# ScalarE copies turned head sums at the opening of their place, ahead of that place's exponentials

## The chip, the cores and the metric

The kernel runs on one core of one Trainium2 chip. The metric is the device time of one execution in microseconds (us), the median of several runs. The engines are TensorE (PE; its weight loads are listed as PEld), VectorE (DVE), ScalarE (ACT), GpSimd (POOL) and SyncE (SP), which here only issues transfers. Each engine works through its own list of instructions in order, and semaphores tie the lists together.

## The reference

Two batches of 1024 tokens of width 256 are normalised, then an attention and a quantised feed-forward network are both added to the input:

```python
xn = _layernorm(x, axis=-1)
x = x + _L0_attn_ref(xn, ...) + _L0_ffn_ref(xn, ...)
# attention, 16 query heads, 4 key heads, T = 1024, causal:
q = concat([q_nope, rope(q_rope)]); k = concat([k_nope, rope(k_rope)])
attn = softmax(mask(einsum('bhqd,bhkd->bhqk', q, k) * scale))
out = einsum('bhqk,bhkd->bhqd', attn, vh).reshape(Bx, Tx, H * V_D) @ W_o
# feed-forward: int8 matmul (256 -> 1024), gelu, int8 matmul (1024 -> 256)
```

## The kernel before, in words

After a stage that prepares weights, keys and latents, a loop runs over `n` = 0 to 31, one step for one query head of one batch; step 32 only finishes. A step has six places `j` = 0 to 5, and in place `j` the unit `UNITS[j]` of query tiles is worked on: `((7,), (3,), (6,), (5, 1), (2,), (0, 4))`, a tile `i` being 128 queries by `(i + 1) * 128` keys. All five engines walk the same steps and places, each with its own list, written out by hand:

- PE, in place `j`: `scores(n, j)` (the scores of the unit into PSUM); `values` of one or two units of head `n - 1`; then the extra work that `misc_of(n)` puts at this place. `scores(n, j)` may only start when the unit three places earlier has been read out for the last time (`lo_done`), because they share PSUM banks. `first_values(n - 1)` in place 5 waits for `low(n, 2)`, and so do the scores of place 5. The first scores of the next step wait for `low(n, 3)`, and for POOL's `q_lo` of that head (`qlo_done`).
- DVE, in place `j`: `maxima(n, j)` (L869), then `low(n, j - 1)` (L877), in place 0 the first part of `normalise` (L890, L894), then the extras.
- ACT, in place `j`: `exponentials(n, j)`: for each tile one exponential into `p_src` (L679) and one in place in PSUM (L685), which `low` subtracts from; then the extras. `exponentials` waits for `maxima`; `low` waits for `exponentials`.
- POOL: `rotate(n + 1)` and `split_query(n + 1)`, six operations in a row that end with `q_lo` (L491), and `keys_low` (L457) where new keys are due.
- SP: `turn_unit(n, u)`: nine transposing transfers `pt <- p_src` in a step (L369, L375), each behind `hi_done` or `lo_done` of its unit, and between them loads of query weights and keys.

The extras with which this document is concerned are the turns. In every odd step from 3 to 31, fifteen steps, the sums of two heads are turned by PE (`turn_pair`, L1267, four transposes into bank 6 or 7; `k` = 1 at the end of place 0, `k` = 0 at the end of place 2), copied by ACT as `o_hi` (`turn_high`, L667) and split by DVE as `o_lo` (`turn_low`, L901), which waits for that copy (`o_hi_done`). Other extras are `query` (places 1 and 4 in nearly every step: PE multiplies, ACT copies to `q_raw`, POOL rotates), `out` (steps with `n % 4` of 1 and 2: PE multiplies the turned sums by the output weights, DVE adds to `acc`), and `ka`, `kb` (keys, in steps 0, 2, 7, 8, 11 and 12: in place 5 DVE sums, ACT copies in `keys_high`, POOL does `keys_low`). Two further turns, after the loop, are not touched.

Of the kernel before, what the change touches and what calls it, by code (L numbers as in the profile page):

```python
# [42 lines left out]
REP = H // HKV  # L43
# [43 lines left out]
def misc_of(n):  # L87

    r, usual = n % REP, []
    if n + 2 < LAST:  # L90
        usual += [(2, "query", 0), (5, "query", 1)] if n == 1 else [(1, "query", 0), (4, "query", 1)]
    if n < LAST:
        if r in (1, 3) and n >= 3:
            usual += [(0, "turn", 1), (2, "turn", 0)]
        if r == 1 and n > REP:
            usual += [(3, "out", 2), (5, "out", 3)]
        if r == 2 and n > REP:
            usual += [(2, "out", 0), (5, "out", 1)]
    return sorted(usual + EXTRA.get(n, []), key=lambda x: x[0])
# [8 lines left out]
def misc_index(n, kind, k):  # L108

    return MISC_BASE + MISC_AT[n, kind, k]  # L110
# [7 lines left out]
def build(nc, x, w_kv_down, w_k_nope, w_k_rope, w_v, w_q_down, w_q_nope, w_q_rope, w_o, w1, b1, w2, b2,  # L118
          cos_rows, sin_rows, out):
    with ExitStack() as ctx:  # L120
# [49 lines left out]
        def misc_bank(idx):  # L170
            return bank[BANK_OF[idx]]
# [253 lines left out]
        def _(pool):  # L425
# [89 lines left out]
            for n in range(LAST):  # L515
                if n + 1 < LAST:
                    rotate(n + 1, misc_index(n - 1, "query", 1) if n else 3)
                    split_query(n + 1)
                for _, kind, k in misc_of(n):
                    if kind == "kb":  # L520
                        keys_low(k)
                if n == 1:
                    weight_integers(0, w1_sb, w1q, INNER // P, "w1q_done")
                    weight_integers(1, w2_sb, w2q, D // P, "w2q_done")
# [19 lines left out]
        def _(act):  # L544
# [57 lines left out]
            def keys_high(n):  # L602
                i = n % 2 if n < 2 else 0
                if n >= 2:
                    act.wait_ge(kr_stored[0], 16 * (n - 1))
                act.wait_ge(S["kr_sum"], n + 1)
                act.activation(k_split[i][:, 0, :], kt_a[i][:, :], ACT.Copy).then_inc(S["kr_hi"], 1)

            def query(n, s, idx, k):
                act.wait_ge(S["misc_full"], idx + 1)  # L610
                if k == 0 and n is not None:
                    act.wait_ge(S["qlo_done"], n - 1)
                act.activation(q_raw[s % 2][:, k * CH:(k + 1) * CH], misc_bank(idx), ACT.Copy, scale=SCALE)\  # L613
                   .then_inc(misc_used(idx), 1)
# [6 lines left out]
            def turned_integers(kind, k, idx):  # L621
                act.wait_ge(S["misc_full"], idx + 1)
                if kind == "x":
                    ins = act.activation(qx_t[:, k % 2, k // 2 * CH:(k // 2 + 1) * CH], misc_bank(idx), ACT.Copy, bias=-MAGIC)  # L624
                elif k < 2:
                    ins = act.activation(w1_t[:, k, :], misc_bank(idx).bitcast(BF16), ACT.Copy)
                else:
                    ins = act.activation(w2_t[:, 4 * (k - 2):4 * (k - 1), :],
                                         misc_bank(idx).bitcast(BF16).rearrange("p (t n) -> p t n", n=D), ACT.Copy)
                ins.then_inc(misc_used(idx), 1)  # L630
# [25 lines left out]
            def wvo_high(k):  # L656
                act.wait_ge(S["wvo_psum"], k + 1)
                act.activation(wvo_hi[:, 2 * k:2 * k + 2, :], bank[WVO_BANKS[k]].rearrange("p (h n) -> p h n", n=D),
                               ACT.Copy, scale=sm["kpow"]).then_inc(S["wvo_hi_done"], 1)

            def latents_high(k, src):
                act.activation(kv_tok[:, 8 * k:8 * k + 8, 0:LAT], src.rearrange("p (t l) -> p t l", l=LAT), ACT.Copy)\
                   .then_inc(S["kvt_hi"], 1)

            def turn_high(pair, k, idx):
                act.wait_ge(S["misc_full"], idx + 1)
                act.activation(o_hi[pair][:, k * CH:(k + 1) * CH], misc_bank(idx), ACT.Copy).then_inc(S["o_hi_done"], 1)  # L667

            def exponentials(n, u):

                at = 0
                if n == 0 and u == 0:
                    act.wait_ge(S["wqr_lo"], 2 * HKV)
                act.wait_ge(S["max_done"], NT * n + LAST_OF[u])
                if n:
                    act.wait_ge(p_in[u], TURNED[u] * n)
                for i in UNITS[u]:
                    w, nb = (i + 1) * P, sm["mcol"][:, NT * (n % 2) + i:NT * (n % 2) + i + 1]
                    ins = act.activation(p_src[u][:, 0, at:at + w], psum[:, COLS[i]:COLS[i] + w], ACT.Exp, bias=nb)  # L679
                    at += w  # L680
                ins.then_inc(S["hi_done"], 1)
                for i in UNITS[u]:
                    w, nb = (i + 1) * P, sm["mcol"][:, NT * (n % 2) + i:NT * (n % 2) + i + 1]
                    ps = psum[:, COLS[i]:COLS[i] + w]
                    ins = act.activation(ps, ps, ACT.Exp, bias=nb)  # L685
                ins.then_inc(S["exp_done"], 1)

            for n in range(LAST + 1):
                s = n % STEPS
                for j in range(NS):  # L690
                    if n < LAST:
                        exponentials(n, j)
                    if n == 0 and j < 4:
                        wvo_high(j)
                    if n == 0 and j == 4:
                        act.wait_ge(S["kvt_psum"], 1)
                        latents_high(0, bank[5])
                    for slot, kind, k in misc_of(n):
                        if slot != j:
                            continue  # L700
                        idx = misc_index(n, kind, k)
                        if kind == "query":
                            query(n + 2, s + 2, idx, k)
                        elif kind in ("w", "x"):
                            turned_integers(kind, k, idx)
                        elif kind == "turn":
                            turn_high(1 if s % REP == 1 else 0, k, idx)
                        elif kind == "kb":
                            keys_high(k)
                        elif kind == "kv":  # L710
                            act.wait_ge(S["misc_full"], idx + 1)
                            latents_high(1, misc_bank(idx))
# [741 lines left out]
```

## Time and profile before

| what | before |
|---|---|
| median of 3 runs | 709.09 us (708.5 to 709.28) |
| the profiled execution, first to last instruction | 704.9 us |
| between that span and the median | 4.2 us |
| PE busy | 622.8 us (88%) |
| DVE busy | 534.4 us (76%) |
| POOL busy | 477.0 us (68%) |
| ACT busy | 460.4 us (65%) |
| copies `o_hi` (L667) | 32, of them 30 in the loop |

The profile is one execution of the program. An engine is busy while it executes; while it waits for a semaphore it is idle, and the views name what ended an idle stretch. Instructions of one engine overlap a little at their ends, so starts are the better clock.

### The profile page before, as it was taken

The page shows a single profiled execution, that of the slowest core. Times are in us where ns is not written, and L with a number is a line of the kernel's source. Part 1 is how long each engine was busy: PE and PEld are TensorE (multiplying, and loading weights), DVE is VectorE, ACT ScalarE, POOL GpSimd, SP SyncE. Part 2 cuts the span into 40 slices and gives each one's busy share as a digit, 9 for nine tenths or more (in the row PEclk, how much of TensorE's full clock was granted, in tenths as well). Part 3 has the DMA queues.
Part 4 walks back from the last instruction along what each step waited for, and adds up shares of the span by engine and source line. Part 5 has one row for each costly group of instructions (what it writes and reads, how often), then busy time and mean ns, then how long its engine had stood idle before and what let it go on. Part 6 is the DMA issues. An engine that isn't in the chain of part 4 may idle for free.

```text
span 704.9 us, 15757 instructions
## 1 busy us (share of the span) xinstructions
PE 622.8 (88%) x6279; PEld 486.1 (69%) x6282; DVE 534.4 (76%) x822; ACT 460.4 (65%) x715; POOL 477.0 (68%) x256
## 2 busy tenths in 40 slices
PE   7989888768989989998998998999899989985956
PEld 5666566557867678776876786778678867774635
DVE  6734889965667968786877777878778777875896
ACT  3465755666766757675768767767687677764754
POOL 2478499955577687768877777877797878710226
PEclk9687999999999999999999999999999999997979
DMA  9773975688898998999989998999799879796003
GB/s 260 255 236 125 225 153 95 109 156 169 206 165 150 159 166 162 147 163 186 181 137 157 156 149 150 165 178 168 131 165 157 151 132 162 134 153 106 9 1 119
DMA packets 323607, 108.32 MB, mean 154 GB/s; under 512 B 305808, under 2 KB 314576, under 8 KB 323408
## 3 DMA queue, kind: packets, MB, share of 16 engines
q1 hardware_dynamic: 322752, 106.74, 79.6%
q8 instruction: 50, 0.82, 0.5%
q10 hardware_dynamic: 784, 0.59, 0.3%
q14 instruction: 21, 0.17, 0.1%
HBM read 21.30 MB, written 10.49 MB: 45 GB/s over the span
## 4 chain that ended last, share of the span: by engine, by line
PE 40%; DVE 27%; ACT 11%; issue 10%; DMA 6%; POOL 5%; SPq 1%; POOLq 0%; DVEq 0%; ACTq 0%
PE psum L1066 37%; DVE small L869 10%; DVE p_src L877 6%; ACT psum L685 5%; DMA pt<-p_src 4%; ACT p_src L679 2%; DMA acc<-in_L_attn_x 2%; DVE o_lo L901 2%; DVE hid L1046 1%; ACT o_hi L667 1%; DVE small L1015 1%; POOL res L540 1%; DVE acc L768 1%; DVE acc L907 1%; PE psum L1267 1%
## 5 line engine op out<-in xcount | busy, mean ns | idle before, releaser
L679 ACT ACTIVATE p_src<-psum,small 128x1024 f16<-128x1024 f32 (+7 forms) x256 | 183.3, 742 | 177.9 <-DVE small L869 177.8
L869 DVE TENSOR_REDUCE small<-psum 128x1 f32<-128x1024 f32 (+7 forms) x256 | 186.3, 748 | 35.0 <-PE psum L1066 34.6
L877 DVE TENSOR_TENSOR p_src<-psum,p_src 128x1024 f16<-128x1024 f32 (+2 forms) x192 | 182.3, 949 | 33.0 <-ACT psum L685 32.5
L685 ACT ACTIVATE psum<-psum,small 128x1024 f32<-128x1024 f32 (+7 forms) x256 | 178.0, 718 | 0.0
L1066 PE MATMUL psum<-k_hi,q_hi 128*128 128x512 f32 (+2 forms) x384 | 159.2, 415 | 20.5 <-DVE p_src L877 10.1
L1066 PE MATMUL psum<-kv_tok,pt 128*128 128x65 f16 (+1 forms) x3456 | 144.3, 197 | 30.6 <-DVE p_src L877 16.7
L1066 PEld LDWEIGHTS psum<-kv_tok,pt 128*128 128x128 f16 x3456 | 121.4, 99 | 71.0 <-issue 35.3
L473 POOL TENSOR_TENSOR q_swap<-q_raw,sin_sb 32x1024 f32<-32x1024 f32 x32 | 75.8, 2370 | 97.7 <-ACT q_raw L613 97.1
L1066 PE MATMUL psum<-k_hi,q_lo 128*128 128x512 f32 (+2 forms) x384 | 133.8, 348 | 0.0
L1066 PE MATMUL psum<-k_lo,q_hi 128*128 128x512 f32 (+2 forms) x384 | 133.3, 347 | 0.0
L1066 PEld LDWEIGHTS psum<-k_hi,q_hi 128*128 128x128 f32 x384 | 75.6, 197 | 29.3 <-issue 12.7
L1066 PEld LDWEIGHTS psum<-k_hi,q_lo 128*128 128x128 f32 x384 | 73.8, 192 | 7.2
L479 POOL TENSOR_TENSOR q_raw<-q_raw,cos_sb 64x1024 f32<-64x1024 f32 x32 | 76.6, 2394 | 2.5
L482 POOL TENSOR_TENSOR q_raw<-q_raw,q_swap 64x1024 f32<-64x1024 f32 x32 | 76.3, 2386 | 2.5
L491 POOL TENSOR_TENSOR q_lo<-q_raw,q_hi 128x1024 fp32r<-128x1024 f32 x32 | 76.3, 2383 | 2.6
L476 POOL TENSOR_TENSOR q_swap<-q_raw,sin_sb 32x1024 f32<-32x1024 f32 x32 | 76.1, 2379 | 2.5
L1066 PEld LDWEIGHTS psum<-k_lo,q_hi 128*128 128x128 f32 x384 | 74.6, 194 | 1.2
L901 DVE TENSOR_TENSOR o_lo<-psum,o_hi 128x512 fp32r<-128x512 f32 x32 | 22.1, 691 | 49.3 <-ACT o_hi L667 49.2
L1066 PE MATMUL psum<-cmask,ident 128*128 128x128 bf16 x256 | 58.4, 228 | 1.1 <-DVE p_src L877 1.1
L1066 PE MATMUL psum<-qc_hi,wq 128*128 128x512 f32 x120 | 53.1, 443 | 2.1 <-ACT ffn_t L624 1.8
L1066 PEld LDWEIGHTS psum<-cmask,ident 128*128 128x128 bf16 x256 | 24.7, 96 | 37.7 <-issue 34.9
L613 ACT ACTIVATE q_raw<-psum 128x512 f32<-128x512 f32 x64 | 39.3, 615 | 5.3 <-PE psum L1066 5.2
(160 smaller groups left out, 924.4 us busy)
## 6 DMA issues: line engine op xcount, KB each, us to landing
pt<-p_src SPq DMA_TRANSPOSE x288, 3.5
wq_split<-w_split SPq DMA_DIRECT2D x4, 1024.0 KB, 5.0
k_rotated<-k_split SPq DMA_DIRECT2D x8, 512.0 KB, 3.4
wq<-wq_split SPq DMA_DIRECT2D x16, 256.0 KB, 4.0
acc<-in_L_attn_x SPq DMA_DIRECT2D x4, 512.0 KB, 7.7
ffn_t<-in_L_attn_W_o SPq DMA_DIRECT2D x1, 2048.0 KB, 19.4
k_hi<-k_rotated SPq DMA_DIRECT2D x8, 256.0 KB, 4.4
k_lo<-k_rotated SPq DMA_DIRECT2D x8, 256.0 KB, 4.9
```

What stands on the lines that cost most here:

```text
L473: pool.tensor_tensor(q_swap[0:HR, :], raw[HR:ROPE, :], sin_sb[HR:ROPE, :], ALU.mult)\
L476: pool.tensor_tensor(q_swap[HR:ROPE, :], raw[0:HR, :], sin_sb[0:HR, :], ALU.mult)\
L479: pool.tensor_tensor(raw[0:ROPE, :], raw[0:ROPE, :], cos_sb[0:ROPE, :], ALU.mult)\
L482: pool.tensor_tensor(raw[0:ROPE, :], raw[0:ROPE, :], q_swap[:, :], ALU.add).then_inc(S["pool_step"], 1)
L491: pool.tensor_tensor(q_lo[n % 2][:, :], q_raw[n % 2][:, :], q_hi[n % 2][:, :], ALU.subtract)\
L613: act.activation(q_raw[s % 2][:, k * CH:(k + 1) * CH], misc_bank(idx), ACT.Copy, scale=SCALE)\
L679: ins = act.activation(p_src[u][:, 0, at:at + w], psum[:, COLS[i]:COLS[i] + w], ACT.Exp, bias=nb)
L685: ins = act.activation(ps, ps, ACT.Exp, bias=nb)
L869: dve.tensor_reduce(sm["mcol"][:, NT * (n % 2) + i:NT * (n % 2) + i + 1], psum[:, COLS[i]:COLS[i] + (i + 1) * P], AX.X, ALU.max, negate=True)\
L877: dve.tensor_tensor(p_src[u][:, 1, :], psum[:, o:o + WIDE[u]], p_src[u][:, 0, :], ALU.subtract)\
L901: dve.tensor_tensor(o_lo[pair][:, c], misc_bank(idx), o_hi[pair][:, c], ALU.subtract).then_inc(misc_used(idx), 1)
L1066: ins = pe.matmul(dst, lhs, rhs, start=start, stop=stop, skip_group_check=True)
```

## The change

In ACT's loop, the copy of a turn is issued ahead of the exponentials of its place in place of behind them. Nothing else moves: PE still turns at the end of its place 0 and 2, and DVE still splits at the end of its own.

```diff
             for n in range(LAST + 1):
                 s = n % STEPS
                 for j in range(NS):
+                    for slot, kind, k in misc_of(n):
+                        if kind == "turn" and slot == j:
+                            turn_high(1 if s % REP == 1 else 0, k, misc_index(n, kind, k))
                     if n < LAST:
                         exponentials(n, j)
                     if n == 0 and j < 4:
...
                             query(n + 2, s + 2, idx, k)
                         elif kind in ("w", "x"):
                             turned_integers(kind, k, idx)
-                        elif kind == "turn":
-                            turn_high(1 if s % REP == 1 else 0, k, idx)
                         elif kind == "kb":
                             keys_high(k)
```

## Rows read from the trace of the kernel before

**Rows 1.** The page's first part: busy us, share, instructions.

```profile
PE 622.8 (88%) x6279; PEld 486.1 (69%) x6282; DVE 534.4 (76%) x822; ACT 460.4 (65%) x715; POOL 477.0 (68%) x256
```

**Rows 2.** Waits of DVE: us in total, times, longest us.

```profile
DVE o_lo L901 <- ACT o_hi L667: 49.2, 30, 1.9
```

**Rows 3.** Stretches, steps 18 to 21: length, busy us (instructions) by engine, PEclk, DMA, GB/s.

```profile
406.80:422.90 16.10, 16.10 (x188) 13.35 (x187) 12.20 (x19) 11.46 (x18) 11.88 (x7) 1.00 0.91 154
422.96:440.66 17.70, 14.84 (x173) 11.50 (x171) 13.29 (x22) 12.52 (x20) 12.82 (x6) 1.00 0.88 150
440.66:455.25 14.59, 13.65 (x162) 10.69 (x163) 12.00 (x18) 11.39 (x19) 12.94 (x6) 1.00 1.02 163
455.25:473.90 18.65, 17.39 (x194) 14.42 (x195) 14.31 (x22) 12.54 (x21) 13.26 (x7) 1.00 0.94 177
```

**Rows 4.** Timeline of PE, step 19: start us, us, instruction, [idle before <-releaser].

```profile
430.88 0.63 PE L1267 MATMUL psum<-identf,o_norm 128*128 128x128 f32 x4
...
433.18 0.28 PE L1066 MATMUL psum<-k_hi,q_lo 128*128 128x256 f32 x1
...
437.88 0.27 PE L1066 MATMUL psum<-kv_tok,pt 128*128 128x65 f16 x3 [1.79 <-DVE p_src L877]
...
440.66 0.47 PE L1066 MATMUL psum<-k_hi,q_hi 128*128 128x512 f32 x1 [1.04 <-DVE p_src L877]
```

**Rows 5.** Timeline of PE, step 21, place 1.

```profile
460.67 0.81 PE L1066 MATMUL psum<-kv_tok,pt 128*128 128x65 f16 x21 [1.26 <-DMA pt<-p_src]
```

**Rows 6.** Timeline of ACT, step 19, place 0.

```profile
426.43 1.11 ACT L679 ACTIVATE p_src<-psum,small 128x1024 f16<-128x1024 f32 x1 [0.22 <-DVE small L869]
...
428.44 0.60 ACT L667 ACTIVATE o_hi<-psum 128x512 fp32r<-128x512 f32 x1
```

**Rows 7.** Timeline of DVE, step 19.

```profile
429.07 0.69 DVE L901 TENSOR_TENSOR o_lo<-psum,o_hi 128x512 fp32r<-128x512 f32 x1 [1.48 <-ACT o_hi L667]
...
430.27 1.21 DVE L877 TENSOR_TENSOR p_src<-psum,p_src 128x1024 f16<-128x1024 f32 x1
...
434.94 0.69 DVE L901 TENSOR_TENSOR o_lo<-psum,o_hi 128x512 fp32r<-128x512 f32 x1 [1.86 <-ACT o_hi L667]
435.55 1.28 DVE L869 TENSOR_REDUCE small<-psum 128x1 f32<-128x768 f32 x2
```

**Rows 8.** Stretches from the first scores to the turn's end, steps 13 and 19.

```profile
320.44:325.35 4.91, 4.91 (x49) 4.01 (x50) 2.87 (x5) 2.03 (x3) 3.25 (x2) 0.65 1.15 159
422.96:426.23 3.27, 3.27 (x51) 2.62 (x50) 3.27 (x6) 1.97 (x4) 3.19 (x2) 1.00 0.83 157
```

**Rows 9.** Timeline of SP, step 19, units 0 to 2.

```profile
430.23 8.85 SPq L375 DMA_TRANSPOSE pt<-p_src  x6
```

**Rows 10.** Instructions on `pt`, 405 to 475: shortest/median/longest ns.

```profile
L375 SPq DMA_TRANSPOSE pt<-p_src x25: 1222/1269/2240, 404.0 to 472.2; - x25
```

**Rows 11.** Timeline of PE, DVE, POOL and PE, step 11 to the start of 13.

```profile
294.05 0.28 PE L1066 MATMUL psum<-k_hi,q_lo 128*128 128x256 f32 x1
...
296.41 1.28 DVE L869 TENSOR_REDUCE small<-psum 128x1 f32<-128x768 f32 x2
...
305.76 1.29 POOL L457 TENSOR_TENSOR k_split<-kt_a,k_split 128x512 fp32r<-128x512 f32 x1 [8.72 <-ACT k_split L607]
...
320.44 0.50 PE L1066 MATMUL psum<-k_hi,q_hi 128*128 128x512 f32 x1 [2.90 <-POOL q_lo L491]
```

**Rows 12.** Timeline of PE and DVE, step 31, place 3.

```profile
632.95 0.28 PE L1066 MATMUL psum<-k_hi,q_lo 128*128 128x256 f32 x1
...
635.32 1.28 DVE L869 TENSOR_REDUCE small<-psum 128x1 f32<-128x768 f32 x2
```

**Rows 13.** Timeline of SP, step 3, and of PE, start of step 4.

```profile
148.98 0.59 SPq L332 DMA_DIRECT2D k_lo<-k_rotated  x1
...
153.55 0.47 PE L1066 MATMUL psum<-k_hi,q_hi 128*128 128x512 f32 x1 [2.41 <-issue]
```

**Rows 14.** The page's transfers: issuer, count, KB each, us to landing.

```profile
k_lo<-k_rotated SPq DMA_DIRECT2D x8, 256.0 KB, 4.9
```

## The prediction

> **What bounds the kernel now.** I read the page's busy times first: PE is busy for 88% of the span and no other engine for more than 76% [rows 1]. That is an average, so the second view was the waits. There the longest wait of DVE in the loop is for exactly the copy that the change moves: `o_lo` waits for `o_hi` 30 times, 49.2 us in all, 1.64 us each [rows 2]. Whether that wait costs anything shows only in the stretches, one for each step [rows 3]. Four steps make a period of 67.04 us, and they differ:
>
> - `n % 4` = 2 (step 18): PE is busy for all of 16.10 us. Nothing else matters there.
> - `n % 4` = 3 (step 19, a turn step): 17.70 us, PE busy for 14.84. The idle 2.86 us stand in two places of PE's timeline, 1.79 us before `first_values` and 1.04 us before the next step's first scores, both until a `low` of DVE [rows 4]. This step runs at the pace of ACT and DVE.
> - `n % 4` = 0 (step 20): 14.59 us, PE busy for 13.65, and it has no turns.
> - `n % 4` = 1 (step 21, the other kind of turn step): 18.65 us, PE busy for 17.39. The missing 1.26 us are one wait for a transposing transfer [rows 5], not for DVE.
>
> So the wait of 1.64 us is on the path in the steps 3, 7, 11, ..., 31, eight of the fifteen, and covered by PE's own work in the other seven. What it is worth must be followed in one step.
>
> **The change, walked through step 19.** Nothing is added or removed: 30 copies of 0.60 us change places with two or more exponentials. Before, ACT begins the exponentials of place 0 at 426.43 and the copy at 428.44 [rows 6]; DVE splits from 429.07, after 1.48 us of idling, and so `low(19, 0)` starts only at 430.27 [rows 7].
>
> After, the copy waits for PE's turn, which ends at 426.23 [rows 8]; it then runs to about 426.85, and the exponentials of place 0 start there, 0.42 us late. They take 428.44 - 426.43 = 2.0 us and end at about 428.9. DVE, whose idling began at 429.07 - 1.48 = 427.6, splits to 428.2, takes the next maxima (0.6 us, by the distance from 429.07 + 0.6 to 430.27) and starts `low(19, 0)` at about 428.95, 1.3 us sooner.
>
> In place 2 PE's turn ends at 430.88 + 0.63 = 431.5 [rows 4], the copy at about 432.1. By then DVE has done its maxima and `low` of the places before, so it splits at 432.1 and is free at 432.75, where it was free at 435.55 [rows 7]. What is late next is PE: the scores of place 3 end at 433.18 + 0.28 = 433.46 [rows 4], and only then can the maxima of place 3 start. They started at 435.55. **The gain of the step is 435.55 - 433.46 = 2.1 us**, the smaller of the two stalls' sum (1.48 + 1.86 = 3.34) and what PE leaves. From there to the next step the order is unchanged, maxima, exponentials, `low(19, 3)`, next scores, 440.66 - 435.55 = 5.1 us, and PE, which loses its 1.79 us of idling, is there in time.
>
> Behind the waiting copy on ACT stand that place's exponentials and the query copies. The exponentials' delay of 0.4 to 0.6 us would reach PE through `low(19, 0)`, which the scores of place 3 need; these start after the turn's end at 431.5, and `low(19, 0)` ends at about 430.1. There are 1.4 us to spare. The moved instructions issue no transfers, and ACT's list has none in the loop. SP's list is passed by nothing, but it must follow: its six transposes of units 0 to 2 start at 430.23 [rows 9], and one issue takes 1.27 us [rows 10], so the sixth can go at 430.23 + 5 x 1.27 = 436.6 and unit 3 at about 437.9, against a `low(19, 3)` that would end at about 438.4. SP just keeps up.
>
> The terms, us gained:
>
> - Steps 15, 19, 23 and 27 (the timeline of 19 stands for all four): 4 x 2.1 = 8.4. Bounds: 0.9 (SP falls behind) to 2.8 each (all of PE's idle time).
> - Steps 7 and 11, which also make keys. Two steps later PE stands idle for 2.90 us until POOL's `q_lo` [rows 11] (step 9 is like it). POOL ran without a break from 305.76, when ACT's copy of the keys released it, to `q_lo`; that copy comes at the end of the DVE and ACT order of step 11. There the maxima of place 3 start at 296.41 and could at 294.05 + 0.28 = 294.33 [rows 11]: 2.1 us sooner, passed on by POOL. 2 x 2.1 = 4.2. Bounds: 0 (if POOL or the keys' store is held elsewhere) to 2.9 each.
> - Step 31, no queries behind it, PE light: the maxima of place 3 start at 635.32; their scores end at 632.95 + 0.28 = 633.23 [rows 12]. That alone gives 2.1. Without queries PE is early in this step and these scores start behind `low(31, 0)`, which gains 1.3 us as in step 19; an estimate of 1.0 of it reaches them, 3.1 in all. The rest, transposes and feed-forward, hangs on DVE and moves along. Bounds: 1.5 to 3.3.
> - Step 3: the next step's scores begin at 153.55, about when `k_lo`, issued at 148.98 [rows 13] with 4.9 us to landing [rows 14], must have arrived. SP is the pace there, so 0.6, between 0 and the 2.1 of the others.
> - Steps 5, 9, ..., 29: 0. PE is the pace; the exponentials come later and the `low` sooner, both inside slack. In 9 and 13 the slow clock (below) makes the copy wait about 1.3 us longer, still with the scores of place 3 behind it. Bounds: -0.3 to +0.3 each.
> - Steps 17, 21 and 25 wait for transfers already [rows 5], and DMA is busy for 0.88 to 1.02 of each step [rows 3]. Closer packing lengthens that wait: -0.5 each, -1.5, between 0 and -2.1 each.
>
> Sum: 8.4 + 4.2 + 3.1 + 0.6 - 1.5 = 14.8. The span of 704.9 becomes 690.1; with the 4.2 us outside the span, as in the runs before, **694 us** against 709.09.
>
> One gain I leave out of the sum. The same work, first scores to end of the turn, takes 4.91 us in step 13, behind the idle 2.90 us, at a granted clock of 0.65 (part of it at 1.2 GHz), and 3.27 us at 1.00, all 2.4 GHz, in step 19 [rows 8]. If the shorter idle time kept the clock up, steps 9 and 13 would give 1.6 us each more. No row says that it would.
>
> **Rivals.**
>
> *Handed back to SP and the transfers.* For it: DMA at 0.93 on average over the period, the four shares weighted by their lengths [rows 3], the wait of 1.26 us [rows 5], an SP that keeps up by half a microsecond. Against it: the average still leaves room for 4 us in a period, and the change takes 2.1. If steps 15, 19, 23 and 27 give 0.9 each, the three waits grow by 1 us each and only one key step pays, 3.6 + 2.1 + 3.1 - 3 = 5.8: 703 us.
>
> *No gain, PE is the pace.* For it: 88% busy [rows 1] and step 18 without a gap. Against it: the idle 2.86 us of step 19 [rows 3]. If those gaps were filled by something else that ends when `low` does now, the time is 709. The Trainium skill ("Perfetto Trace Analysis", Identifying the Most-Contended Engine) says to take the engine with the highest occupancy as the bottleneck and to work on that one first, but also that the matmul share is a poor measure. By its first half this edit, which takes nothing from PE, is worth nothing, 709 us; the trace agrees for step 18 and not for step 19.
>
> *Slower: ACT stands behind PE.* The copy now waits at the head of ACT's list for PE, and everything behind it waits too. If the delay of the exponentials, 0.6 us for the copy alone, went through to the next step in all 30 places, that is 18 us: 727. It decides where `low(n, 0)` ends after PE could start the scores of place 3, that is where the 1.4 us of step 19 are gone. Step 13 comes nearer: its turn ends 4.91 us behind its first scores against 3.27 in step 19 [rows 8].
>
> **How the numbers follow.** A difference of 0.2%, 1.4 us, is about what a measurement of this kernel can tell. My forecast (a gain of 9 to 23 us) has 0.70, the transfers' rival 0.16, no gain 0.07, slower 0.07. Faster is 0.70 + 0.16 = 0.86. The forecast's own range is 686 to 700: its upper end is a gain of 9.0, with 1.2 in each of the steps 15 to 27, 2.1 from one key step and 2.1 in step 31; its lower end is the upper bounds together, 4 x 2.8 + 2 x 2.9 + 3.3 + 2.1 = 22.4. Taking in most of the transfers' rival, 686 to 702 leaves out about 2 in 10.
>
> **What would show it.** The waits: `o_lo` for `o_hi` should fall from 49.2 us to under 20, with what is left in place 2 of the steps where PE's turn is late. PE's 1.79 us before `first_values` in steps 15, 19, 23 and 27 should be gone and their length be about 15.6 us; steps 18 and 20 should keep 16.1 and 14.6. PE's wait for `q_lo` at steps 9 and 13 should be shorter, and those steps begin 2 us sooner after step 7 and 11. I am wrong if the steps 15, 19, 23 and 27 keep 17 us or more (SP or DMA), if steps 17, 21 and 25 grow by more than 1 us, or if ACT shows waits for PE before `o_hi` that DVE's `low` inherits.

## The result, and the profile after

The changed kernel takes 689.17 us in the median of 4 runs (687.82 to 692.66), the kernel before 709.18 us (708.5 to 711.04) beside it. The ratio is 0.9739 (95% interval 0.9708 to 0.9771): 18.5 us less by the ratio, 20.0 by the medians. Forecast were 694 us and a gain of 15. A second set of four runs of the same kernel, told of below, gave 0.9747 (0.9693 to 0.9801).

The profiled execution has a span of 690.7 us and was itself the slowest of the four, 692.66 us. The waits first: us in total, times, longest. The kernel before:

```profile
DVE small L869 <- PE psum L1066: 34.6, 39, 2.9
ACT p_src L679 <- DVE small L869: 177.8, 134, 7.2
```

The changed kernel (its lines are numbered up to one higher):

```profile
DVE small L870 <- PE psum L1067: 54.0, 67, 3.8
...
DVE o_lo L902 <- ACT o_hi L667: 3.1, 16, 0.5
```

```profile
ACT p_src L679 <- DVE small L870: 134.8, 96, 7.2
ACT o_hi L667 <- PE psum L1268: 24.9, 19, 3.7
```

The 49.2 us of [rows 2] have become 3.1. DVE's maxima now wait 54.0 us for PE's scores, 19.4 more than before, and ACT waits 24.9 us for PE's turns, which it never did before the loop's end; ACT's waits for the maxima have fallen by 43.0. A wait has thus moved onto ACT, and the step lengths tell whether it costs anything. Here are the stretches of steps 18 to 21, with the columns of [rows 3]:

```profile
403.16:419.32 16.16, 16.16 (x189) 13.41 (x187) 11.87 (x18) 11.30 (x18) 11.42 (x7) 1.00 0.94 162
419.32:434.68 15.36, 14.42 (x173) 11.48 (x171) 13.49 (x22) 12.43 (x20) 12.84 (x6) 1.00 0.92 162
434.68:449.45 14.77, 13.78 (x162) 10.71 (x163) 11.99 (x18) 11.39 (x19) 12.94 (x6) 1.00 1.14 175
449.45:468.21 18.76, 17.42 (x195) 14.46 (x196) 15.72 (x25) 12.73 (x22) 14.56 (x7) 1.00 0.94 171
```

Step 19 has gone from 17.70 to 15.36 us, the others have kept their lengths within 0.2 (the stretches of steps 18 and 21 in [rows 3] end 0.06 and 0.03 us short of the next step's first scores). PE's idle time in step 19 has fallen from 2.86 to 0.94 us. Step 19 on ACT and DVE shows how, beside [rows 6] and [rows 7]:

```profile
422.63 0.60 ACT L667 ACTIVATE o_hi<-psum 128x512 fp32r<-128x512 f32 x1
423.12 1.11 ACT L679 ACTIVATE p_src<-psum,small 128x1024 f16<-128x1024 f32 x1
...
427.91 0.60 ACT L667 ACTIVATE o_hi<-psum 128x512 fp32r<-128x512 f32 x1 [0.98 <-PE psum L1268]
```

```profile
423.87 0.68 DVE L902 TENSOR_TENSOR o_lo<-psum,o_hi 128x512 fp32r<-128x512 f32 x1
...
425.24 1.22 DVE L878 TENSOR_TENSOR p_src<-psum,p_src 128x1024 f16<-128x1024 f32 x1
...
428.54 0.69 DVE L902 TENSOR_TENSOR o_lo<-psum,o_hi 128x512 fp32r<-128x512 f32 x1 [0.16 <-ACT o_hi L667]
429.56 1.29 DVE L870 TENSOR_REDUCE small<-psum 128x1 f32<-128x768 f32 x2 [0.33 <-PE psum L1067]
```

The place 2 copy now waits 0.98 us for PE's turn, DVE loses 0.16 us behind it, and the maxima of place 3 wait 0.33 us for PE. They start 429.56 - 419.32 = 10.24 us into the step; before it was 435.55 - 422.96 = 12.59. That is the whole gain of the step, 2.35 us by these starts and 2.34 by its length.

Ahead of the loop this execution lost 5 us which the change has no part in. The stretch from the start to the first scores, in the kernel before, here, and in the second profile of the changed kernel:

```profile
0.00:63.23 63.23, 56.58 (x260) 41.52 (x260) 36.74 (x94) 29.62 (x59) 32.41 (x37) 0.83 0.73 226
```

```profile
0.00:68.18 68.18, 58.45 (x261) 43.57 (x261) 36.95 (x94) 29.83 (x59) 31.80 (x37) 0.80 0.69 209
```

```profile
0.00:62.96 62.96, 54.92 (x261) 40.70 (x261) 36.75 (x94) 29.64 (x59) 32.42 (x37) 0.86 0.75 227
```

The seventh column is the granted clock, a mean over times at 1.2 and at 2.4 GHz. So the difference of the two spans, 704.9 - 690.7 = 14.2 us, is too small by about these 5 us, and the second profile's, 704.9 - 686.4 = 18.5, is a fair one. I use its step lengths below.

### The profile page after: what moved, and what is told of

It is laid out like the page before. It is cut to its first block, busy times and chain, and to the rows that moved or that the text cites. A ratio compares the mean times of both kernels' runs of the same rounds, so it can differ in the third digit from the quotient of the medians.

```text
span 690.7 us, 15760 instructions
## 1 busy us (share of the span) xinstructions
PE 620.6 (90%) x6282; PEld 487.2 (71%) x6282; DVE 539.2 (78%) x822; ACT 459.3 (66%) x715; POOL 476.7 (69%) x256
## 4 chain that ended last, share of the span: by engine, by line
PE 61%; DVE 18%; ACT 6%; POOL 5%; issue 5%; DMA 4%; SPq 0%; POOLq 0%; DVEq 0%; ACTq 0%
PE psum L1067 57%; DVE small L870 5%; DVE p_src L878 4%; DMA pt<-p_src 3%; ACT psum L685 2%; PE psum L1268 2%; ACT p_src L679 2%; DVE hid L1047 2%; DVE small L1016 1%; DMA acc<-in_L_attn_x 1%; POOL res L540 1%; DVE acc L769 1%; POOL q_raw L482 1%; POOL q_swap L473 1%; POOL q_swap L476 1%
## 5 line engine op out<-in xcount | busy, mean ns | idle before, releaser
L878 DVE TENSOR_TENSOR p_src<-psum,p_src 128x1024 f16<-128x1024 f32 (+2 forms) x192 | 182.5, 951 | 35.6 <-ACT psum L685 34.5
L534 POOL TENSOR_TENSOR acc<-acc,b_row 128x512 f32<-128x512 f32 x8 | 9.9, 1278 | 44.0 <-DMA b_row<-in_L_ffn_b 32.9
```

The source lines that it names most:

```text
L878: dve.tensor_tensor(p_src[u][:, 1, :], psum[:, o:o + WIDE[u]], p_src[u][:, 0, :], ALU.subtract)\
```

## The experiments

All are changes of one of the two kernels; ratios are to the kernel before, run beside each set on the same chip.

**The two kinds of step apart.** The condition of the early copy is narrowed, and the copies left out stay behind the exponentials:

```diff
-                        if kind == "turn" and slot == j:
+                        if kind == "turn" and slot == j and n % REP == 3:
```

> Copies moved only in the steps with n % 4 = 3 (16 of the 30). Theory (only these steps run at the pace of ACT and DVE): 2.3 us in each of 15, 19, 23, 27, as much behind 7 and 11, about 3 in 31 and 3 together, 17 us in all, about 692 us against 709. Rival (each of the 30 copies gives the same share of the 20 us): 16/30 of it, 10.7 us, 698.5 us.

Measured: 693.22 us, ratio 0.9795 (0.9723 to 0.9866).

> Copies moved only in the steps with n % 4 = 1 (14 of the 30). Theory (PE covers the wait there): 0 to 2.5 us, from steps 17 and 29 alone, 707 to 709 us. Rival (same share for each copy): 9.3 us, 700 us. The slower rival (ACT behind PE): the exponentials' delay shows here first, 0.6 us x 14 = 8 us, 717 us.

Measured: 708.66 us, ratio 0.9993 (0.9953 to 1.0033). Fourteen of the thirty moves are worth nothing that can be measured, and no loss shows either. The step lengths are plainer than the times. Step 19 with the copies of `n % 4` = 3 moved:

```profile
417.02:432.38 15.36, 14.41 (x173) 11.47 (x171) 13.50 (x22) 12.46 (x20) 12.83 (x6) 1.00 0.82 164
```

and with those of `n % 4` = 1 moved:

```profile
424.63:442.35 17.72, 14.83 (x173) 11.47 (x171) 13.31 (x22) 12.53 (x20) 12.83 (x6) 1.00 0.86 149
```

The second kernel gains most in one place, steps 29 and 30 together: 32.40 us (591.49 to 623.89) against 33.65 before and 33.67 with only the other kind moved. Step 30 is the first that has no queries for PE. Before, PE stood idle in it until DVE's `o_norm`, and with the copies of step 29 moved this wait is gone:

```profile
611.77 0.47 PE L1066 MATMUL psum<-k_hi,q_hi 128*128 128x512 f32 x1 [0.59 <-DVE o_norm L894]
```

**The two places apart.** Only `k == 1`, the copy of place 0, and only `k == 0`, that of place 2:

```diff
+                        if kind == "turn" and slot == j and k == 1:
```

> Only the copies of place 0 moved (15 of 30). Theory: in step 19 low(19, 0) comes 1.3 us sooner, but the split of place 2 still stands behind the exponentials of place 2, and the maxima of place 3 start about 1.1 us sooner: 6 x 1.1 + 1.5 = 8 us, 701 us. Rival (each copy alike): 10 us, 699 us.

Measured: 700.84 us, ratio 0.9885 (0.9852 to 0.9917).

> Only the copies of place 2 moved (15 of 30). Theory: the split of place 2 ends at 433.66 in step 19's time in place of 435.55, 1.9 us sooner, close to the end of PE's scores: 6 x 1.9 + 2 = 13 us, 696 us; with place 0 alone the two add up to more than the whole change, since PE's scores are the floor of both. Rival (each copy alike): 10 us, 699 us.

Measured: 691.33 us, ratio 0.9741 (0.9681 to 0.9801), less than the 696 expected and not to be told from the whole change. Step 19 of the first and of the second:

```profile
420.52:437.17 16.65, 14.57 (x173) 11.47 (x171) 13.40 (x22) 12.49 (x20) 12.84 (x6) 1.00 0.89 159
```

```profile
416.51:432.27 15.76, 14.69 (x172) 11.49 (x171) 13.21 (x21) 12.39 (x20) 12.84 (x6) 1.00 0.92 161
```

The gains are 17.70 - 16.65 = 1.05 us (1.1 expected) and 17.70 - 15.76 = 1.94 us (1.9 expected). Their sum, 2.99, is more than the 2.34 of both: the end of PE's scores is the floor, as walked through; with both moved the maxima of place 3 wait 0.33 us for these scores, with one place alone they don't wait. With 0.4 us more in each of six steps (the four and the two key steps) the second should be some 2.4 us behind the whole change. Its profile shows where it made that up: step 9 takes 17.29 us and step 13 17.82, against 18.81 and 18.68, with the granted clock at 1.00 (last section). Whether this belongs to the kernel or to the one profiled execution is not shown.

**ACT held longer on purpose.** One or three further copies of the same bank, into a tile that the loop doesn't use, stand ahead of each early copy:

```diff
+                for _ in range(extra):
+                    act.activation(spare[:, 0:CH], misc_bank(idx), ACT.Copy).then_inc(S["spare_done"], 1)
+                    extras[0] += 1
+                    act.wait_ge(S["spare_done"], extras[0])
                 act.activation(o_hi[pair][:, k * CH:(k + 1) * CH], misc_bank(idx), ACT.Copy).then_inc(S["o_hi_done"], 1)
```

> The changed kernel with one further copy of the same bank, into a spare tile, ahead of each of the 30 copies, so that ACT is held 0.6 to 0.7 us longer each time. Theory (the delay of the exponentials ends in slack; the floor is PE's scores of place 3): within 2 us of the changed kernel, about 690 us. Rival (ACT at the head of its list hands its delay through to the next step): 30 x 0.65 = 19 us more, 708 us.

Measured: 691.93 us, ratio 0.9759 (0.9701 to 0.9816).

> The same with three further copies ahead of each, 2.0 us longer on ACT. Theory: now the slack is used up. In steps with n % 4 = 3 the split of place 2 ends about 2.0 us behind the end of PE's scores, the steps are back near 17.4 us, and the others begin to lose too: 15 to 22 us more than the changed kernel, 704 to 711 us. Rival (delay handed through from the first): 30 x 2.0 = 60 us more, 748 us. A theory in which the copies don't matter at all: 689 us.

Measured: 708.29 us, ratio 1.0009 (0.998 to 1.0038). Step 19 with one and with three further copies:

```profile
415.09:430.66 15.57, 14.52 (x173) 11.46 (x171) 13.33 (x22) 13.58 (x22) 12.84 (x6) 1.00 0.90 161
```

```profile
426.13:443.71 17.58, 14.84 (x173) 11.50 (x171) 13.40 (x22) 15.86 (x26) 12.81 (x6) 1.00 0.76 151
```

The first adds 1.15 us of ACT's time and 0.2 us to the step; the second adds 3.4 and takes back nearly all of the gain. DVE's rows in step 19, with one further copy:

```profile
424.94 0.69 DVE L908 TENSOR_TENSOR o_lo<-psum,o_hi 128x512 fp32r<-128x512 f32 x1 [0.48 <-ACT o_hi L673]
425.55 1.28 DVE L876 TENSOR_REDUCE small<-psum 128x1 f32<-128x768 f32 x2
```

With three the old stalls are back:

```profile
431.96 0.69 DVE L908 TENSOR_TENSOR o_lo<-psum,o_hi 128x512 fp32r<-128x512 f32 x1 [1.19 <-ACT o_hi L673]
...
437.99 0.69 DVE L908 TENSOR_TENSOR o_lo<-psum,o_hi 128x512 fp32r<-128x512 f32 x1 [1.22 <-ACT o_hi L673]
```

In the changed kernel the split of place 2 starts 428.54 - 419.32 = 9.22 us into the step, with one further copy 424.94 - 415.09 = 9.85. Of these 0.63 us, 0.33 were to spare, the wait of the maxima of place 3 for PE, which is gone here; most of the rest, 0.2 us, is in the step's length. With three the split starts 437.99 - 426.13 = 11.86 us into the step, 2.64 later, and the step is 2.22 longer. So what a delay of the place 2 copy has to spare is about 0.3 us, and beyond that it is handed on. The rival that hands all of it on, in all 30 places, is out (708 us were forecast for the first kernel); its mechanism is real, with the price starting later.

**What is next: the wait for `q_lo`.** Before steps 9 and 13 PE still stands idle 2.4 us for POOL. The key work of steps 7 and 11 is moved to sooner places:

```diff
-         7: [(3, "ka", 4), (5, "kb", 4)], 8: [(3, "ka", 5), (5, "kb", 5)],
-         11: [(3, "ka", 6), (5, "kb", 6)], 12: [(3, "ka", 7), (5, "kb", 7)]}
+         7: [(1, "ka", 4), (3, "kb", 4)], 8: [(3, "ka", 5), (5, "kb", 5)],
+         11: [(1, "ka", 6), (3, "kb", 6)], 12: [(3, "ka", 7), (5, "kb", 7)]}
```

> The changed kernel with the key work of steps 7 and 11 in places 1 and 3 in place of 3 and 5. Theory (PE's wait before steps 9 and 13 is the chain of ACT's key copy and seven POOL operations behind it): the waits of 2.4 and 2.5 us go, and with them the slow clock at the start of these steps, 1.6 us each, against 1 to 2 us for DVE's key work in a step that runs at DVE's pace: 682 to 685 us. Rival (another wait stands right behind): 688 us or more.

Measured: 686.41 us, ratio 0.9677 (0.9634 to 0.9721), between the theory's 685 and the rival's 688. Then with `(3, "ka")` and `(4, "kb")`:

> The changed kernel with only the second half of the key work of steps 7 and 11 moved, from place 5 to place 4. Theory: the key copy comes 2 to 3 us sooner, which is most of the waits of 2.4 and 2.5 us: 684 to 686 us. Rival (another wait stands right behind): 688 us or more.

Measured: 685.25 us, ratio 0.9664 (0.963 to 0.9699). That looked like the theory, but the profile didn't. Step 13 of the second kernel on PE:

```profile
309.38 0.50 PE L1067 MATMUL psum<-k_hi,q_hi 128*128 128x512 f32 x1 [0.22 <-POOL q_lo L491]
...
316.04 0.81 PE L1067 MATMUL psum<-kv_tok,pt 128*128 128x65 f16 x21 [2.47 <-DMA pt<-p_src]
```

The wait for `q_lo` is down to 0.22 us, and 2.47 us of waiting for a transpose have come in place 1. Over the execution PE's wait for transposes rises:

```profile
PE psum L1067 <- DMA pt<-p_src: 8.6, 7, 2.3
...
PE psum L1067 <- POOL q_lo L491: 5.4, 3, 2.5
```

is the changed kernel (its second profile has 9.6 us, 8 times, of such waits for transposes), and

```profile
PE psum L1067 <- DMA pt<-p_src: 14.8, 9, 2.6
```

the one with the keys in places 3 and 4. Steps 7 to 14 take 138.6 us in it, 138.4 and 139.6 in the two profiles of the changed kernel. The same kernel was therefore run again:

> The changed kernel with the second half of the key work of steps 7 and 11 in place 4, a second time. Its first ratio was 0.9664 against 0.974 to 0.975 for the changed kernel, but its profile shows no gain in the loop: steps 7 to 14 take 138.6 us together, 138.4 in the changed kernel. If the loop tells the truth, the ratio is 0.970 to 0.975 now; if the first ratio does, 0.964 to 0.969.

Measured: 689.64 us, ratio 0.9721 (0.967 to 0.9773). That is where the loop put it, but the interval reaches into the other forecast too, and in this execution steps 7 to 14 took 137.0 us (PE's waits for transposes over the execution: 13.1). In all three kernels with moved keys (both orders, and the repeat) steps 7, 8, 11 and 12 together take 64.2 to 64.3 us against 68.5 in the changed kernel, and steps 9 and 13 take 1.7 to 4.4 us longer, so of these 4.3 us between 2.6 and nothing is left. A kernel faster than the changed one is not shown; a gain of 1 or 2 us is not ruled out.

**The loads ahead of the transposes.** SP's loads of query weights and keys, at the end of a step, are issued behind unit 2 of the next:

```diff
+                        if u == 2 and later:
+                            loads(*later.pop(0))
...
+                    if 0 <= s - 2 < REP or s % REP == REP - 1:
+                        later.append((n, g, s))
```

> The changed kernel with the key work of steps 7 and 11 ending in place 4, and SP's loads of query weights and keys issued behind unit 2's transposes of the next step in place of ahead of unit 0's. Theory (PE's waits for transposes in steps 9, 13, 17, 21 and 25 come from these loads standing ahead of the transposes on SP and the queue): 14.8 us of such waits fall by 8 to 10, and with the clock kept up 2 to 3 more: 674 to 679 us. Rival (the transposes themselves are as fast as the DMA can go): 684 to 687 us, as without it.

Measured: 688.24 us, ratio 0.9707 (0.9661 to 0.9753).

> The changed kernel with only SP's loads moved, as in the kernel beside it. Theory: the wait for q_lo at steps 9 and 13 stays at 2.4 us, the waits for transposes in steps 17, 21 and 25 (1.3, 1.4 and 0.7 us) go: 4 us, 685 us. Rival (DMA at its limit): 689 us.

Measured: 688.32 us, ratio 0.9713 (0.9668 to 0.9758). Both miss the theory; the second meets its rival. (The first has the keys in places 3 and 4 too, the second has not.) PE's wait for transposes stays at 12.6 us in the first and 8.5 in the second; in step 13 of the first it only comes later, ahead of the 24 products of the next place:

```profile
311.37 0.51 PE L1074 MATMUL psum<-k_hi,q_hi 128*128 128x512 f32 x1 [0.19 <-POOL q_lo L498]
...
321.29 1.07 PE L1074 MATMUL psum<-kv_tok,pt 128*128 128x65 f16 x24 [2.49 <-DMA pt<-p_src]
```

The order of the loads decides where the waits come: in steps 17 and 21 they come one place later as well, and in step 25 alone the wait is gone (17.26 and 17.38 us against 18.05 and 18.07 in the changed kernel). It is not what makes them in the whole. That SP and the DMA engines together have no more room in these steps fits the rows, but nothing here took load off them, so it is argued and not shown.

**The changed kernel again.**

> The changed kernel unaltered, beside the two kernels of this set. Expected: a ratio near 0.974 again. The profiled execution shows whether the 5 us that the stage ahead of the loop took longer in the first profile belong to the change (then the loop begins near 68 us again) or to the execution (then anywhere from 61 to 68 us, as in the other kernels).

Measured: 689.73 us, ratio 0.9747 (0.9693 to 0.9801); the loop begins at 62.96 us. The 5 us belonged to the first profiled execution.

## Why the prediction was right, point by point

- *The steps that pay* (`n % 4` = 3) and those that don't: shown by the two halves, 15.36 against 17.72 us in step 19.
- *2.1 us in steps 15, 19, 23 and 27*: measured 2.34 in each (15.34 to 15.36 us against 17.68 to 17.70), 9.4 together for 8.4. SP kept up, with 0.2 us to spare: its six transposes ended at 426.39 + 7.94 = 434.33, `low(19, 3)` at 433.31 + 1.22 = 434.53. The term is short by 0.25 us because I took the end of PE's scores of place 3 from the old timeline as it stood. They too had waited a little for `low(19, 0)`, which ended at 430.27 + 1.21 = 431.48 [rows 7]; they began at 431.54, 0.66 us behind the start of PE's turn, and in the changed kernel 427.63 - 427.24 = 0.39 us behind it. I saw this for step 31 and not here. The PE rows, before and after:

```profile
430.88 0.63 PE L1267 MATMUL psum<-identf,o_norm 128*128 128x128 f32 x4
431.54 0.50 PE L1066 MATMUL psum<-k_hi,q_hi 128*128 128x512 f32 x1
```

```profile
427.24 0.63 PE L1268 MATMUL psum<-identf,o_norm 128*128 128x128 f32 x4
427.63 0.48 PE L1067 MATMUL psum<-k_hi,q_hi 128*128 128x512 f32 x1
```

  That PE's scores then are the floor is shown by the wait of 0.33 us for them and by the two places, whose separate gains add up to 2.99.
- *4.2 us by way of POOL, steps 7 and 11*: steps 7 and 8 together went from 36.59 to 34.26 us, steps 11 and 12 from 36.62 to 34.27, 4.7 in all. The chain through the key copy and POOL was right: in step 11 the maxima of place 3 start 10.24 us into the step in place of 12.59, and the same 2.35 us show where PE's wait for `q_lo` ends. Moving the keys confirms it: nearly all of that wait goes, 2.47 us become 0.22.
- *3.1 us in step 31*: from its first scores to the end 82.27 us before, 79.20 after (79.63 in the first profile): 3.1. The maxima of place 3 start 9.39 us into the step in place of 12.69, 3.3 sooner. That the end agrees so well is luck in part: with none of step 31's copies moved (only those of `n % 4` = 1) this stretch took 81.21 us, 1.1 less than before, and with all of them moved it took up to 79.88.
- *0.6 in step 3*: 24.86 to 24.65, 0.2; with its copies left as they were it took 25.11, so this term can't be told from nothing.
- *0 in steps 5, 9, ..., 29*: right for time in the whole (ratio 0.9993), not for step 29. I had not gone through steps 29 and 30, the second of which has no queries for PE; there the copy was on the path, and 33.65 us became 32.40.
- *-1.5 for transfers in steps 17, 21 and 25*: **this is the step of the prediction that failed.** They went from 19.03, 18.68 and 18.10 us to 17.67, 18.87 and 18.07: 1.2 us gained. Closer packing did not lengthen the waits by more than 0.2 us in any of the three; what I had priced at 0.5 each, without a row that gives a price, is not there. Step 17 alone gained. Before, PE waited there twice for a transpose, 0.63 and 0.84 us; the second wait, the first of these rows, is gone in the changed kernel, and the first one is the second row (second profile):

```profile
396.79 0.90 PE L1066 MATMUL psum<-kv_tok,pt 128*128 128x65 f16 x24 [0.84 <-DMA pt<-p_src]
```

```profile
385.88 0.81 PE L1067 MATMUL psum<-kv_tok,pt 128*128 128x65 f16 x21 [0.26 <-DMA pt<-p_src]
```

  It repeats: with all copies moved and the loads left alone step 17 takes 17.67 to 17.76 us in five profiles, while steps 21 and 25 differ among these by 0.5 and 0.8. Why the wait went is open: with either half of the change step 17 took 18.65 to 18.92, with either place 17.9.
- *The clock left out of the sum*: rightly. Behind a wait of 2.47 us step 13 begins at a mean clock of 0.69, in the second profile of 0.50.

By steps the second profile gains 9.4 + 4.7 + 3.1 + 0.2 + 1.2 + 1.2 = 19.8, of which other steps and the start give 1.3 back: 18.5. Most of that is step 13, 19.91 us against 18.84 before and 18.68 in the first profile, by the clock (last section). The forecast of 14.8 was low by 1.5 + 1.2 = 2.7 in the failed term, 1.2 in steps 29 and 30 and 0.25 us six times, 1.5, and high by 0.4 in step 3 and by the 1.3 of other steps: 3.7 in all. The 1.4 us that the prediction says a measurement can tell was too fine: the 95% interval of the result is some 4.5 us wide.

The rivals: no gain falls with step 19. The Trainium skill ("Perfetto Trace Analysis", Identifying the Most-Contended Engine) says to optimise the engine with the highest occupancy first, and also that matmul busy time does not tell well how close a kernel is to its limit. By the first half, taken with PE's 88%, nothing was to be had; the trace disagrees by 2.34 us in step 19. Slower, by ACT standing behind PE, falls with the doubled copies, and the four copies show what it takes for its mechanism to cost the whole gain. The prediction's sign for it, ACT's waits for PE that DVE's `low` inherits, came half true: the waits are there, but `low` waits 34.5 us for ACT in place of 32.5. Handed back to the transfers was not what this change met, but it is in part what the next one met: with POOL's wait removed steps 9 and 13 took 1.7 to 4.4 us longer, with waits for transposes in its place, against 4.3 us won in the steps before them.

## What to carry to other kernels

A consumer's long wait is worth only what the step around it lets through: go through each kind of step, find what becomes the floor, and take the gain as the distance to that floor, which may itself have been waiting for the same thing. Where two engines share a hand-over in every step, the producer should do it before its own long work as long as its input comes soon; ACT's new waits for PE, 24.9 us in all, cost nothing that shows here, 0.6 us more at each copy cost 0.2 us in a step, and some 2 us more took the gain back. When a gain in run time has no counterpart in the step lengths, run it again before believing either: one profile is one execution, and steps that wait for transfers or follow a clock change differ from one to the next.

## What the runs showed of the hardware that was not expected

The stage ahead of the loop, the same instructions in all these kernels, took from 61.17 us (granted clock 0.89) to 68.18 us (0.80) in the profiled executions. These 7 us are of the size of the run-to-run spread of the kernel before, 704.5 to 714.4 us, but of that kernel only one execution was profiled, so that they make up the spread is not shown. Steps such as 15, 19, 23 and 27 repeat to 0.02 us.

The clock after an idle stretch was not the same each time. Behind a wait of 2.47 us for `q_lo`, step 13 of the changed kernel began at a mean of 0.69, part of it at 1.2 GHz. In the second profile the same step, behind the same wait, ran its first 5 us wholly at 1.2 GHz, and took 19.91 us in place of 18.68. Behind 2.57 us step 9 of the kernel with only place 2 moved stayed at 2.4 GHz:

```profile
320.61 0.80 PE L1067 MATMUL psum<-k_hi,q_hi 128*128 128x512 f32 x1 [2.47 <-POOL q_lo L491]
320.61:325.50 4.89, 4.89 (x49) 3.64 (x50) 2.18 (x3) 0.84 (x3) 3.39 (x2) 0.69 1.12 152
```

```profile
315.41 0.80 PE L1067 MATMUL psum<-k_hi,q_hi 128*128 128x512 f32 x1 [2.47 <-POOL q_lo L491]
315.41:320.41 5.00, 5.00 (x44) 3.76 (x44) 2.29 (x3) 0.77 (x2) 3.56 (x2) 0.50 1.22 172
```

```profile
249.93 0.50 PE L1069 MATMUL psum<-k_hi,q_hi 128*128 128x512 f32 x1 [2.57 <-POOL q_lo L491]
249.93:267.22 17.29, 17.29 (x195) 14.47 (x195) 14.00 (x22) 11.31 (x19) 15.39 (x8) 1.00 1.07 173
```

In the nine other profiles that have this wait (2.45 to 3.13 us), the two of the changed kernel among them, the clock was below 1.00 behind it in both steps, 9 and 13; in this one it was so in neither. What decides between the two no run here shows.
